# Third part's expert results: written back in place and gathered by slot, instead of scattered by token

**Trace summary.** The page is one execution under the profiler, slowest core; times in us unless marked ns, Lnnn a source line. Parts: engine busy times, 40 slices in busy tenths (PEclk is TensorE's granted clock), DMA queues, the critical chain, the costliest instruction groups (busy, mean ns, idle before and its releaser), DMA issues. The chain is left out here.

```text
span 437.9 us, 6764 instructions
## 1 busy us (share of the span) xinstructions
PE 327.2 (75%) x2066; PEld 240.2 (55%) x2066; DVE 250.3 (57%) x842; ACT 155.2 (35%) x370; POOL 149.3 (34%) x172
## 2 busy tenths in 40 slices
PE   2559899998868668387678999996776338798960
PEld 1227546464347657366444666542676338797860
DVE  2759666785675552357566677675464214445532
ACT  2322255455423522132224544542222114444540
POOL 3211021202531330601631021637074745535560
PEclk9867699999998996879989999997668959989995
DMA  7425631300535829854502230026554468869924
GB/s 264 139 72 134 192 84 26 86 1 0 167 88 146 247 64 274 263 134 114 136 22 49 71 75 12 25 61 224 141 162 152 129 163 266 275 209 330 330 97 144
DMA packets 49475, 60.97 MB, mean 139 GB/s; under 512 B 7933, under 2 KB 32259, under 8 KB 49440
## 3 DMA queue, kind: packets, MB, share of 16 engines
q1 hardware_dynamic: 41904, 52.24, 41.0%
q0 software_dynamic: 3520, 6.34, 4.3%
q10 hardware_dynamic: 4016, 1.97, 1.5%
HBM read 40.66 MB, written 12.37 MB: 121 GB/s over the span
## 5 line engine op out<-in xcount | busy, mean ns | idle before, releaser
L978 PE MATMUL ps_s<-xT,fw 128*128 128x128 f32 x488 | 78.1, 304 | 21.2 <-DVE xT L1337 14.6
L978 PEld LDWEIGHTS ps_s<-xT,fw 128*128 128x128 f32 x488 | 69.6, 216 | 24.6 <-DVE xT L1337 17.9
L683 ACT ACTIVATE probs<-ps_s 103x512 f32<-103x512 f32 (+1 forms) x96 | 56.0, 596 | 62.4 <-PE ps_s L887 56.5
L1167 DVE TENSOR_REDUCE negm<-ps_a 128x4 f32<-128x308 f32 x128 | 54.6, 471 | 25.2 <-PE ps_a L867 18.4
L590 POOL DMA_INDIRECT routed<-pay,slot x48 | 47.7, 993 | 50.5 <-DVE slot L1292 22.2
L607 POOL DMA_INDIRECT expert_out<-xt x46 | 45.6, 992 | 37.5 <-ACT xt L748 25.9
L1327 DVE SCALAR_TENSOR_TENSOR qr<-qr,ps_s 128x256 f32<-128x256 f32 x46 | 19.2, 418 | 56.3 <-ACT qr L738 31.7
L886 PE MATMUL ps_s<-qs,ks 128*103 128x512 f32 (+1 forms) x96 | 45.2, 471 | 2.8 <-ACT probs L683 1.4
L867 PE MATMUL ps_a<-ks,qs 128*128 128x308 f32 x128 | 40.4, 354 | 5.8 <-DVE negm L1167 5.6
L564 POOL TENSOR_SCALAR ve<-mv 128x4 f32<-128x4 f32 x16 | 3.7, 230 | 117.0 <-DVE mv L1117 115.3
L887 PE MATMUL ps_s<-augT,aug 128*103 128x512 f32 (+1 forms) x96 | 38.7, 403 | 0.0
(11 more groups left out here) (166 smaller groups left out, 541.9 us busy)
## 6 DMA issues: line engine op xcount, KB each, us to landing
fw<-f_in SPq DMA_DIRECT2D x46, 384.0 KB
fw<-f_in SPq DMA_DIRECT2D x30, 321.0 KB
qs<-qhl SPq DMA_DIRECT2D x128, 64.0 KB, 2.0
xt<-routed SPq DMA_DIRECT2D x46, 65.0 KB
routed<-xt ACTq DMA_DIRECT2D x2, 960.0 KB, 5.1
xt<-routed SPq DMA_DIRECT2D x30, 64.0 KB
routed<-xt SPq DMA_DIRECT2D x30, 64.0 KB
routed<-pad SPq DMA_DIRECT2D x18, 65.0 KB, 2.4
```

The lines of the kernel that those rows point to most:

```text
L683: nc.scalar.activation(probs[0:KSIZE[j], s, :], ps_s[(NS * n + s) % SCORE_BANKS][0:KSIZE[j], :], ACT.Exp, scale=SCALE).then_inc(exp_ok, 1)
L978: last = nc.tensor.matmul(up_bank[j % 2][:, c * P:(c + 1) * P], weights_of(j)[:, c * P:(c + 1) * P], xT[j % 2][:, :], start=True, stop=True)
L1167: nc.vector.tensor_reduce(negm[:, i, g * HPG:(g + 1) * HPG], a[:, 0:GK].rearrange("p (h k) -> p h k", h=HPG), AX.X, ALU.max, negate=True). ...
```

**Timings so far.**

| what | value |
|---|---|
| time, median of 3 runs | 438.18 us (435.85 to 442.14) |
| time of the profiled execution | 439.72 us |
| its span in the profile | 437.9 us, mean granted clock of PE 0.887 |
| PE busy | 327.2 us (75%), 2066 matmuls |
| DVE busy | 250.3 us (57%) |
| ACT busy | 155.2 us (35%) |
| POOL busy | 149.3 us (34%), 172 instructions |
| POOL scatters of tokens (L590) | 48, 47.7 us |
| POOL scatters of results (L607) | 46, 45.6 us |
| POOL gathers of the first layer (L620) | 16, 15.3 us |
| moved by DMA | 60.97 MB, mean 139 GB/s |

**Reference program.**

```python
x = x + tanh(g_xattn[0]) * L0_xattn(layernorm(x), ctx)     # 16 heads, 77 keys
x = x + tanh(g_ffn[0])   * L0_ffn(layernorm(x))            # one expert per token, relu
x = x + tanh(g_xattn[1]) * L1_xattn(layernorm(x), ctx, ctx, mask)
x = x + tanh(g_ffn[1])   * L1_ffn(layernorm(x))
...
# L1_ffn
topk_vals, topk_idx = top_k(x @ w_gate.T, 2)
probs = softmax(topk_vals)
out = zeros_like(x)
for e in range(8):
    w_e = sum(probs * (topk_idx == e), axis=-1)
    g = silu(x @ w_gate_proj[e].T)
    u = x @ w_up_proj[e].T
    out = out + ((g * u) @ w_down_proj[e].T) * w_e[..., None]
```

**Modification.** Part 2 is handled as parts 0 and 1 are. SP writes its tile results back in place in `routed[2]` (with the two numbers behind each row), and POOL gathers them by slot, two gathers of 128 rows in each of eight steps from step 174 on, into a spare stretch of `probs`; DVE adds from there. The pad rows of part 2 are no longer written by SP once the plan is known: ACT fills the whole region of part 2 with pad rows in eight pieces at steps 4, 9, ... 39 of the first layer, and the scatters of tokens to part 2 wait for them. `routed[2]` and `routed[3]` have 7 blocks behind the experts' regions instead of 1. Part 3 goes on as before.

```diff
--- before.py
+++ after.py
@@ -56,7 +56,10 @@
 BLOCKS = REGION // P
 EXPERT_BLOCKS = PART_TOKENS // P
 DUMMY = E * BLOCKS
+SPARE = TILES[-1] - PART_TOKENS * CHOICES[1] // P
 FILL_AT = [1, 2]
+PIECES = 8
+PIECE_AT = [5 * i + 4 for i in range(PIECES)]
 PAY = D + 2
 ROW = [D, PAY]
 FW = [2 * HID + D + HC, 3 * HID]
@@ -111,7 +114,8 @@
 SECOND_FRONT = 6
 TILE_AT = [51, 70, SECOND + 51, SECOND + 77]
 WEIGHTS_AHEAD, ROWS_AHEAD = 5, 7
-RETURN_AT = TILE_AT[2] + TILES[2] + LAG_OUT + 4
+GATHER_AT = max(TILE_AT[2] + TILES[2] + LAG_OUT, SECOND + LAST + TAIL["scatter3"]) + 1
+RETURN_AT = GATHER_AT + TPB
 END = TILE_AT[3] + TILES[3] + LAG_OUT
 STEPS = range(AT["stats"], END + 2 * NB + 1)
 
@@ -172,8 +176,8 @@
     return [(p, k - TILE_AT[p]) for p in range(PARTS) if 0 <= k - TILE_AT[p] <= TILES[p] - 1 + LAG_OUT]
 
 
-def layer_of(j):
-    return int(j >= FIRST[2])
+def kept(j):
+    return j < FIRST[PARTS - 1]
 
 
 def bcast(ap, axis, n):
@@ -195,7 +199,7 @@
         def sem(name):
             return ctx.enter_context(nc.semaphore(name))
 
-        routed = [nc.dram_tensor(f"routed{p}", ((DUMMY + 1 if p // 2 else TILES[p]) * P, ROW[p // 2]), F32, kind="Internal").ap() for p in range(PARTS)]
+        routed = [nc.dram_tensor(f"routed{p}", ((DUMMY + SPARE if p // 2 else TILES[p]) * P, ROW[p // 2]), F32, kind="Internal").ap() for p in range(PARTS)]
         expert_out = nc.dram_tensor("expert_out", (CHOICES[1] * TOKENS, D), F32, kind="Internal").ap()
 
 
@@ -313,6 +317,7 @@
         zeros = xt[:, 0, 0:D]
         up_bank = ps_s
         turn_bank = [ps_n, ps_d]
+        both = [[probs[:, :, :].rearrange("p s c -> p (s c)")[:, NB * SEQ + (CHOICES[1] * b + c) * TPB * PAY:NB * SEQ + (CHOICES[1] * b + c + 1) * TPB * PAY] for c in range(CHOICES[1])] for b in range(PART_NB)]
         vtmp = [yin[0], [probs[:, NS // 2 + j, :] for j in range(KT)]]
         kr2, cxk = yin[0][2][:, 0:NB * KEYS], yin[0][3][:, 0:NB * KEYS]
 
@@ -384,12 +389,12 @@
         def loaded(j):
 
             before = range(j % ROWS, j, ROWS)
-            return r_ld[j % ROWS], 16 * (1 + sum(1 if layer_of(m) else 2 for m in before))
+            return r_ld[j % ROWS], 16 * (1 + sum(2 if kept(m) else 1 for m in before))
 
         def returned(j):
 
-            if layer_of(j):
-                return f_put[j % ROWS], 16 * len([m for m in range(j % ROWS, j + 1, ROWS) if layer_of(m)])
+            if not kept(j):
+                return f_put[j % ROWS], 16 * len([m for m in range(j % ROWS, j + 1, ROWS) if not kept(m)])
             return r_ld[j % ROWS], 32 * len(range(j % ROWS, j + 1, ROWS))
 
         def last_tiles(p):
@@ -406,7 +411,7 @@
 
 
         def return_at(b):
-            return RETURN_AT + 3 * b if b < PART_NB else END + b
+            return RETURN_AT + TPB * b if b < PART_NB else END + b
 
         @block.sync
         def _(sp):
@@ -440,12 +445,11 @@
             def dummy_rows():
 
                 sp.wait_ge(ld_pad, 16)
-                for p in range(PARTS // 2, PARTS):
-                    sp.dma_start(routed[p][DUMMY * P:(DUMMY + 1) * P, :], pad[:, :]).then_inc(padded[p], 16)
+                sp.dma_start(routed[PARTS - 1][DUMMY * P:(DUMMY + SPARE) * P, :].rearrange("(k p) c -> p k c", p=P), bcast(pad[:, :], 1, SPARE)).then_inc(padded[PARTS - 1], 16)
 
             def pad_rows(p):
 
-                sp.wait_ge(pad_ok, p - PARTS // 2 + 1)
+                sp.wait_ge(pad_ok, 1)
                 _, offsets = nc.values_load_multi_w_load_instructions(
                     pad_at[p][0:1, :], engines=(mybir.EngineType.SP,), min_val=0, max_val=(DUMMY - 1) * P * PAY,
                     skip_runtime_bounds_check_because="no expert has more rows than a part has tokens")
@@ -477,11 +481,11 @@
             def load_rows(p, t):
                 j = FIRST[p] + t
                 if p // 2 and t % SLOTS == 0:
-                    rows_from[p].update(offsets(p, 1, t, min(SLOTS, TILES[p] - t), DUMMY * P * PAY))
+                    rows_from[p].update(offsets(p, 1, t, min(SLOTS, TILES[p] - t), (DUMMY + SPARE - 1) * P * PAY))
                 if t == 0:
                     for n in range(PART_NB * p, PART_NB * (p + 1)):
                         sp.wait_ge(scattered[n], 16 * TPB * CHOICES[p // 2])
-                    if p // 2:
+                    if p == PARTS - 1:
                         sp.wait_ge(padded[p], 16 * (E + 1))
                 if j >= ROWS:
                     sp.wait_ge(*returned(j - ROWS))
@@ -496,7 +500,7 @@
             def keep_tile(p, t):
                 j = FIRST[p] + t
                 sp.wait_ge(f_y, j + 1)
-                sp.dma_start(tile_rows(p, t), rows_of(j)[:, 0:D]).then_inc(r_ld[j % ROWS], 16)
+                sp.dma_start(tile_rows(p, t), rows_of(j)[:, 0:ROW[p // 2]]).then_inc(r_ld[j % ROWS], 16)
 
             def load_results(b):
                 p = part_of(NB + b)
@@ -516,16 +520,16 @@
 
             for k in STEPS:
                 for p in plans(k):
-                    if p // 2:
+                    if p == PARTS - 1:
                         pad_rows(p)
                 for b in range(NB):
-                    if k == return_at(b):
+                    if b >= PART_NB and k == return_at(b):
                         load_results(b)
                     if k == return_at(b) + 5:
                         store(b)
                 for p in range(PARTS):
                     planned = at_step(PART_NB * p + PART_NB - 1, "plan")
-                    if p < 2 and LAG_OUT <= k - TILE_AT[p] < TILES[p] + LAG_OUT:
+                    if p < PARTS - 1 and LAG_OUT <= k - TILE_AT[p] < TILES[p] + LAG_OUT:
                         keep_tile(p, k - TILE_AT[p] - LAG_OUT)
                     for t in range(TILES[p]):
                         if k == max(planned, TILE_AT[p] + t - WEIGHTS_AHEAD):
@@ -583,6 +587,8 @@
                     pool.wait_ge(slot_ok, PARTS // 2 + n - NB + 1 if l else part_of(n) + 1)
                     if l == 0:
                         pool.wait_ge(filled[part_of(n)], 16)
+                    if part_of(n) == 2:
+                        pool.wait_ge(padded[2], 16 * PIECES)
                     if l:
                         pool.wait_ge(pay2_ok, n - NB + 1)
                 for c in range(CHOICES[l]):
@@ -620,6 +626,18 @@
                     pool.indirect_dma_start(
                         out=yin[0][b][:, i * D:(i + 1) * D], out_offset=None,
                         in_=routed[p], in_offset=bass.IndirectOffsetOnAxis(ap=slot[0][:, t:t + 1], axis=0)).then_inc(y_ld[0][b][0], 16)
+
+            def gather_both(i):
+
+                if i == 0:
+                    for j in last_tiles(2):
+                        pool.wait_ge(*returned(j))
+                    pool.wait_ge(pv_ok, KT * NB * LAYERS)
+                for c in range(CHOICES[1]):
+                    b, at = i // TPB, i % TPB * PAY
+                    pool.indirect_dma_start(
+                        out=both[b][c][:, at:at + PAY], out_offset=None,
+                        in_=routed[2], in_offset=bass.IndirectOffsetOnAxis(ap=slot[c][:, i:i + 1], axis=0)).then_inc(y_ld[1][b][c], 16)
 
             for k in STEPS:
                 for n in due("project", k):
@@ -643,8 +661,10 @@
                     if n >= NB:
                         gather(n - NB)
                 for p, t in tile_steps(k):
-                    if p >= 2 and t >= LAG_OUT:
+                    if p == PARTS - 1 and t >= LAG_OUT:
                         put_tile(p, t - LAG_OUT)
+                if 0 <= k - GATHER_AT < PART_NB * TPB:
+                    gather_both(k - GATHER_AT)
 
 
         @block.scalar
@@ -752,9 +772,18 @@
                 act.wait_ge(s_zero, 1)
                 act.dma_start(routed[p].rearrange("(k p) c -> p k c", p=P), bcast(zeros, 1, TILES[p])).then_inc(filled[p], 16)
 
+            def fill_piece(i):
+
+                blocks = E * BLOCKS + SPARE
+                at = slice(blocks * i // PIECES * P, blocks * (i + 1) // PIECES * P)
+                act.wait_ge(ld_pad, 16)
+                act.dma_start(routed[2][at, :].rearrange("(k p) c -> p k c", p=P), bcast(pad[:, :], 1, (at.stop - at.start) // P)).then_inc(padded[2], 16)
+
             for k in STEPS:
                 for n, s in score_tiles(k):
                     exps(n, s)
+                if k in PIECE_AT:
+                    fill_piece(PIECE_AT.index(k))
                 for p in range(PARTS // 2):
                     if k == FILL_AT[p]:
                         fill_rows(p)
@@ -1295,7 +1324,7 @@
 
                 l, nt = p // 2, TILES[p]
                 a = ring()
-                if l:
+                if p == PARTS - 1:
                     link(nc.vector.tensor_tensor(pad_row[:, :], a[0:1, 0:E], ebase[0:1, :], ALU.add))
                     nc.vector.tensor_scalar(pad_at[p][:, :], pad_row[:, :], float(PAY), None, ALU.mult).then_inc(pad_ok, 1)
                 link(nc.vector.tensor_tensor(gt[:, :, :], bcast(a[:, 0:E], 2, EXPERT_BLOCKS), bcast(cst[:, C_K128:C_K128 + EXPERT_BLOCKS], 1, E), ALU.is_gt))
```

(13 more changed lines are left out.)

**Predicted.** The prediction took GpSimd's queue in the fourth part as the limit, with VectorE's wait agreeing: 438.2 us before, +8 for delayed scatters, +1 pad fill, -2 for the stretch from 341 to 357, gives 445 us, range 434 to 452.

**Effect.** Run time went up by 3.2%.

The changed kernel takes 454.07 us (median of 10 runs, 449.46 to 457.99) against 438.84 us before (10 runs, 435.81 to 442.14): a ratio of 1.0315, with a 95% interval of 1.0265 to 1.0366. It is slower by 15 us by the medians. Medians are over all executions, ratios and intervals over those in the faster of the two states in which this kernel runs. Its profiled execution took 453.08 us, with a span of 451.3 us.

What follows compares the result with a forecast made beforehand.

Steps and rivals of the forecast that it cites:

- push the last part's scatters back: Fourth part, GpSimd's queue: 16 gathers ahead of most result scatters move the last start from 425.87 to 433.8 us, +8 us.
- within 2%: Whole kernel: the class of times within 2% of the kernel before, chance 0.47; slower by over 2% had 0.40.
- The issue time of a gather: GpSimd's queue: a gather takes 0.96 us, 1.26 us with its gap, so 16 gathers take 16 x 1.26 us.
- the seventh scatter: Fourth part on GpSimd: behind 16 gathers and six scatters, the seventh starts at 413.3 us instead of 398.78.
- the 385.5 it assumed: GpSimd near the end: gathers can begin only when the third part's last rows have landed, about 385.5 us.
- the other 16 follow at 1.28 us: Fourth part on GpSimd: after the seventh scatter 16 more follow at 1.28 us each, the last starting at 433.8 us.
- VectorE's 10 us of waiting: Fourth part's 15th tile: VectorE's second addition waits for gathers from about 405 to about 415 us; tiles stand still 10 us.
- the stretch from 341 to 357 us: Before the fourth part, TensorE busy only 3.4 of 16 us: 2 us taken off the time.
- the strongest way to another end: Stretch of 16 us made by GpSimd's and SyncE's third-part row traffic closes by about 12 us, giving 435 us.
- The pad fill: First layer: filling 79 blocks, 5.3 MB in eight pieces, was allowed +1 us.
- The claim that the removed scatters cost nothing: Third part: its 23 scatters taken off GpSimd stand where GpSimd has slack, so none is on the path.

**Why the prediction was wrong.**

**The cause.** The 16 gathers stand in GpSimd's in-order queue between the first result scatters of the last part, so that these come every 3.85 us instead of every 1.61. With the gathers left out and all else of the change kept, the kernel takes 429.8 us, 1% less than before (435.2 on that chip): the gathers are the whole loss. GpSimd copies of the same length in their place give 444.95 us, so 15.2 us are what a queue held for that long costs when copies hold it. Real gathers take 8.6 us more than copies (451.72 against 443.09 on another chip, where the kernel before took 434.3); counted from the gathers' place to the end, in three traces of each, it is 6 to 7 us, and the copies' part 11.5 to 12. The rest of the change gains 4 to 5 us. The three together give +18 to +19 us; measured were +17.5 on the chip where gathers and copies were compared and +15.2 in the result.

**Direction: right; mechanism: right in its first half.** The prediction said that the gathers would push the last part's scatters back, by 8 us in all, and gave 445 us with a range of 434 to 452. Its likeliest class was still "within 2%", with 0.47 against 0.40 for slower. The issue time of a gather (0.955 us and a gap of 0.30) was read rightly from the first layer's gathers. That the seventh scatter was forecast at 413.3 us and came at 411.19 is partly luck: the gathers began 5.6 us earlier than the 385.5 it assumed, and behind the last one GpSimd waited 3.50 us for ScalarE's result.

**The step that failed: "the other 16 follow at 1.28 us".** It takes it that 16 finished tiles stand ready once the gathers are through, so that only GpSimd's queue counts, and puts the last scatter's start at 433.8 us. It started at 439.58. The 16 steps after the seventh scatter took 28.4 us (411.19 to 439.58), or 1.77 us each, because none stood ready: GpSimd waited for ScalarE's results, and the tiles had stood still as well. Between 390 and 411 us TensorE worked 4.87 of 21 us, and only six tiles were finished by 410 us. The sum added the queue's delay at its end and put the tiles' own standstill at nothing but VectorE's wait.

**What held the tiles.** With real gathers it was the hand-over from TensorE to ScalarE, described below, and not the return of row buffers: the rows of the sixteenth tile had been issued when TensorE and ScalarE stood at the eighth and ninth. With copies ten of the last 16 steps do take 1.28 us, as forecast, and the last scatter starts at 430.76 us, 5.3 us later than that pace alone would give (an estimate: 405.00 for the seventh, and 16 steps of 1.28 us). Where copies stood in for the gathers and VectorE was kept free of waits, seven waits of 9.1 us in all for weights show one way back from a late queue to the tiles: SyncE's row loads kept the rhythm of the late scatters (3.4 us against 3.69), because each needs a buffer that a scatter gives back, and the weights stood behind them. How the 15.2 us are shared between this way and the scatters' own line at the end wasn't tried.

**VectorE's 10 us of waiting: not the cause.** The prediction took its wait for the second addition as a second path of the same length. In the changed kernel's trace it never waits for a gather: the additions run at 414.25 and 422.39 us without idle time ahead of them. Moved behind most of the tiles, they give 1.1 us (451.72 to 450.59). With copies in the gathers' place the wait is there, 8.6 us, and moving it still gives only 0.3 us (443.09 to 442.84), both inside the spread of the executions: the waits for weights behind the row buffers and for the scatters take its place. A wait that is seen is worth what the next limit leaves of it.

**What wasn't in the sum: the gathers' own 6 to 9 us.** With nearly the same time in the queue, real gathers cost 451.72 us and copies 443.09. In both traces of the changed kernel ScalarE starts many us after TensorE's matmuls for the same tile have ended as modelled: 17.7 and 17.4 us for the fourth part's eighth and ninth tile in the first (384.93 to 402.61, 394.44 to 411.87), 11.5 and 20.1 us in the second. The profile doesn't name a releaser; ScalarE's waits of this kind are 24.9 us in all between 374 and 420 us in the second (16.5 and 8.4), against 4.9 us with copies in the same stretch (4.5 and 0.4). It isn't the traffic: the same 16 blocks loaded by SyncE take 430.71 us, 1 us above the kernel without gathers. Nor is it every DMA of GpSimd's: plain ones in the same places take 434.46 us, and from their place to the end 53.3 us against 53.0 without any. What holds the hand-over from TensorE to ScalarE up stays open. The Trainium skill, "SBUF — State Buffer", section "Who interferes with whom", has one rule, that only the port pair which VectorE and GpSimd share causes contention, and that DMA contends with no engine. By that rule gathers would cost no more than copies of equal length; the 8.6 us say that something outside it is at work, and its name isn't known from these runs.

**The terms on the gaining side.** The prediction gave 2 us for the stretch from 341 to 357 us, where TensorE worked 3.43 of 16 us, and named its closing as the strongest way to another end. The kernel without gathers is 4 to 5 us faster than before, so this side was mis-sized too: 4 to 5 us instead of 2 - 1 = 1. That stretch shows the same late hand-over: in the trace before, GpSimd's token scatters and the third part's result scatters made one run from 337.03 to 354.54 us, TensorE's matmuls for a tile ended, as modelled, at 343.46 (the first line), and ScalarE's tanh for it started at 356.25.

```profile
342.41 1.06 PE L978 MATMUL ps_s<-xT,fw 128*128 128x128 f32 x8
...
356.25 0.38 ACT L738 ACTIVATE qr<-ps_s 128x256 f32<-128x256 f32 x1 [10.07 <-issue]
```

In the changed kernel the run is only token scatters, from 329.38 to 341.70, and ScalarE is back at 343.70. That the shorter run is the reason was argued from these two traces and not tried alone. The pad fill, for which 1 us was allowed, shows no cost: the token scatters of the second layer's second batch element start at 295.56 us instead of 297.93, with the DMA share between 30 and 90 us up from 0.37 to 0.63.

**The claim that the removed scatters cost nothing** followed from GpSimd's slack near the end, which is right there, and was carried over to the stretch before it, where the queue was full.

**What to carry to other kernels.**

Before work is put into an in-order queue, look at what the items behind it release: here each scatter gave back a row buffer, and with copies a queue at 3.7 us a tile where the tiles need 1.6 slowed the loads that feed the loop, not its end alone. Compare the queue's new time per step with the step itself; where it is larger, the excess can come back through the buffers. Where a trace's releaser has no name, find an operation's true partner by counting both sides in order, and compare kernels by the time from the changed place on as well as by the whole. A copy of the same length in the place of the suspected operation, and a kernel without it, split a loss into queue time and the operation's own effect in two runs.

**What the runs showed of the hardware.**

A row-indexed DMA of 128 rows holds GpSimd for 0.955 us plus a gap of 0.30 us, a plain one of the same block for 0.56 us (1.11 for two). The Trainium skill, "DMA: Bandwidth & Descriptors", section "Issuing engines are not separate DMA queues", says that starting DMAs on several engines only saves the sequencer's time for starting them, usually small next to the DMA itself. The runs show that who issues, and in what form, can decide the cost: with the 16 blocks loaded by SyncE the kernel took 430.7 us and with GpSimd's plain DMAs 434.5 (before, on that chip: 435.2), with row-indexed ones 451.7 on a chip where the kernel before took 434.3.

GpSimd's unbroken runs of row-indexed DMAs (0.30 us between them) go with late hand-overs from TensorE to ScalarE, for gathers and for scatters. Told from the modelled end of a tile's matmuls to ScalarE's tanh for that tile, and with the run's bounds: 17.7 us in the gathers' run (379.87 to 407.68), 12.8 us in the run of scatters from 337.03 to 354.54 of the kernel before, 5.5 us in a run of six scatters of the kernel without gathers (377.87 to 385.32), 5.6 us in the scatters from 405.00 to 419.23 of the kernel with copies, 3.9 us in those from 395.37 to 408.40 of the kernel with plain DMAs. Without such a run the tanh starts within 0.1 us of the modelled end where ScalarE is free (377.06 to 377.10 in the changed kernel). In the kernel before ScalarE went on 1.7 us after the run's end. That is a coincidence in time, seen in five kernels; no run changed the gaps between such DMAs to try it.
